# Cached attention: keys laid out transposed in HBM, and the output product moved ahead of the P turns

**Trace summary.** The page is one execution under the profiler, slowest core; times in us unless marked ns, Lnnn a source line. Parts: engine busy times, 40 slices in busy tenths (PEclk is TensorE's granted clock), DMA queues, the critical chain, the costliest instruction groups (busy, mean ns, idle before and its releaser), DMA issues. The chain is left out here.

```text
span 1310.4 us, 27879 instructions
## 1 busy us (share of the span) xinstructions
PE 1253.1 (96%) x7384; PEld 1088.9 (83%) x7384; DVE 902.4 (69%) x2265; ACT 668.3 (51%) x1888; POOL 826.9 (63%) x938
## 2 busy tenths in 40 slices
PE   5984999999999999999999999999999999999797
PEld 3763888888888888888888888888888888888686
DVE  4662777777777777777777777777777777777365
ACT  3221555555555555555555555555555555555221
POOL 1246677777777777777677777777777777775100
PEclk8996999999999999999999999999999999999899
DMA  8843443344333433343334433443444333431201
GB/s 294 280 159 115 101 107 96 98 107 110 105 107 110 106 104 105 97 98 110 106 105 107 110 106 104 105 99 96 110 102 110 105 110 106 103 106 38 71 26 41
DMA packets 76275, 143.22 MB, mean 109 GB/s; under 512 B 19410, under 2 KB 32602, under 8 KB 76258
## 3 DMA queue, kind: packets, MB, share of 16 engines
q1 hardware_dynamic: 61666, 103.15, 28.9%
q0 software_dynamic: 12288, 33.57, 8.9%
q10 hardware_dynamic: 2304, 6.29, 1.3%
HBM read 134.44 MB, written 8.53 MB: 109 GB/s over the span
## 5 line engine op out<-in xcount | busy, mean ns | idle before, releaser
L857 ACT ACTIVATE P<-P,nb,rstd 128x640 f32<-128x640 f32 x256 | 235.3, 920 | 322.9 <-DVE nb L947 316.5
L61 POOL DMA_INDIRECT raw<-in_kv,row_at x256 | 249.7, 975 | 114.9 <-issue 62.1
L941 DVE CUSTOM_DVE_ANT_0 P<-bank,mask 128x640 f32<-128x640 f32 x256 | 211.1, 824 | 128.5 <-PE bank L762 119.1
L848 ACT ACTIVATE pT_hi<-bank 128x512 fp32r<-128x512 f32 x320 | 179.0, 610 | 158.9 <-PE bank L779 158.9
L923 DVE TENSOR_TENSOR pT_lo<-bank,pT_hi 128x512 fp32r<-128x512 f32 x320 | 201.6, 675 | 1.3 <-ACT pT_hi L848 1.3
L779 PEld LDWEIGHTS bank<-ident,P 128*128 128x128 f32 x1280 | 146.4, 140 | 38.7 <-ACT P L857 21.7
L779 PE MATMUL bank<-ident,P 128*128 128x128 f32 x1280 | 174.3, 275 | 3.3 <-ACT P L857 3.3
L734 PE MATMUL b_q<-wg_hi,xT 128*128 (+1 forms) x512 | 138.3, 391 | 0.0
L786 PE MATMUL b_o<-pT_hi,v_hi 128*128 128x512 f32 x320 | 136.5, 427 | 1.6 <-DVE pT_lo L923 1.6
L786 PE MATMUL b_o<-pT_lo,v_hi 128*128 128x512 f32 x320 | 126.4, 395 | 0.0
L786 PE MATMUL b_o<-pT_hi,v_lo 128*128 128x512 f32 x320 | 125.7, 393 | 0.0
(11 more groups left out here) (190 smaller groups left out, 2681.7 us busy)
## 6 DMA issues: line engine op xcount, KB each, us to landing
xT<-x1T_dram SPq DMA_DIRECT2D x64, 512.0 KB, 3.7
wg_raw<-in_wg SPq DMA_DIRECT2D x71, 320.0 KB, 2.9
bc<-rden_dram SPq DMA_DIRECT2D x64, 256.0 KB, 3.9
mask<-mask_dram SPq DMA_DIRECT2D x64, 160.0 KB, 3.1
w_raw<-in_loraT SPq DMA_DIRECT2D x5, 1024.0 KB, 6.5
x1T_dram<-base_raw ACTq DMA_DIRECT2D x8, 512.0 KB, 2.9
raw<-in_kv,row_at POOLq DMA_INDIRECT x256
xT_raw<-in_xT SPq DMA_DIRECT2D x8, 256.0 KB, 7.1
```

The lines of the kernel that those rows point to most:

```text
L61: pool.indirect_dma_start(keep["kv"][:, slot, a].rearrange("p a d -> p (a d)"), None, rows, bass.IndirectOffsetOnAxis(ap=keep["row_at"][sl ...
L848: A.activation(pT_hi[:, k % NPT], bank[(k % 4) // 2][:, 512 * (k % 2):512 * (k % 2) + 512], ACT.Copy).then_inc(s_pth, 1)
L857: A.activation(P[:, h], P[:, h], ACT.Exp, bias=nb[:, h:h + 1], scale=rstd[:, par, h:h + 1], accum_out=den[:, h:h + 1]).then_inc(s_ex, 1)
L941: V.tensor_tensor_reduce(out=halves(P[:, h]), in0=bank[h % 2][:, :].rearrange("p (t n) -> p t n", t=2)[:, :, 0:NKEY // 2], in1=halves(mask ...
```

**Old kernel.**

| what | value |
| --- | --- |
| time, median of three runs | 1311.95 us |
| the profiled execution: time, span | 1312.16 us, 1310.4 us |
| PE, DVE, ACT, POOL busy (whole span) | 96%, 69%, 51%, 63% |
| granted TensorE clock, mean | 0.983 |
| one unit, between the P turns of two following units (in the timeline) | 17.2 us |
| ScalarE, one high part of P turns (L848) | 610 ns |
| VectorE, one low part of P turns (L923) | 675 ns |
| DMA share in one unit (617.2 to 634.4 us) | 0.38 |
| GpSimd, one issue of an indirect transfer (L61), four a unit | 975 ns |
| PE idle in the change from layer 0 to the attention | 14.5 us |

**Computes.**

```python
q = _rope(_rmsnorm(q, q_norm_w), pos)                # x @ Wq.T, (8, 128, 32, 128)
k = _rope(_rmsnorm(k, k_norm_w), pos)                # x @ Wk.T, (8, 128, 8, 128)
kc = k_cache[block_table].reshape(bsz, 512, HK, D)   # pages picked by a table
vc = v_cache[block_table].reshape(bsz, 512, HK, D)
k_all = jnp.concatenate([kc, k], axis=1)             # 640 keys
v_all = jnp.concatenate([vc, v], axis=1)
scores = jnp.einsum('bqhd,bkhd->bhqk', q, k_all) * SCALE
scores = jnp.where(valid, scores, -1e+30)
probs = jax.nn.softmax(scores, axis=-1)
o = jnp.einsum('bhqk,bkhd->bqhd', probs, v_all).reshape(bsz, seqlen, HQ * D)
return jnp.einsum('bse,de->bsd', o, Wo)
```

**Modification.**

- The host lays the cached keys out transposed inside a page, 128 head elements by 32 keys. SyncE loads each of a unit's 16 pages with a transfer of its own (128 rows of 128 bytes), at page numbers read from SBUF into registers. TensorE's four turns of cached keys are gone; ScalarE makes the high part and GpSimd the low part out of SBUF, in place of ScalarE and VectorE out of PSUM.
- The values come by one indirect transfer a unit in place of four; the keys are reordered to suit (key numbers of the mask too).
- TensorE does the output product of the unit before ahead of all P turns, and VectorE adds it to the sum ahead of the first low part of P turns.
- The loads of activations and masks are issued by ScalarE and not by SyncE. krot_b, one term of the rotated own key, stands in PSUM.
- In layer 0 the identity gets a semaphore of its own, and 32 page loads are issued by SyncE.

```diff
-def load_kv(nc, pool, t, keep, u, slot):
-
-    rows = t["kv"].rearrange("g o k n -> (g o k) n")
-    nc.gpsimd.tensor_copy(keep["row_at"][slot][:, :], keep["rows"][:, bass.ds(u * LT, LT)]).then_inc(keep["s_row"], 1)
+def page_numbers(nc, keep, u):
+
+    return nc.values_load_multi_w_load_instructions(
+        keep["pages"][0:1, bass.ds((u % B) * NPP, NPP)], engines=(mybir.EngineType.SP,), min_val=0, max_val=63)[1]
+
+
+def load_k(nc, sp, t, keep, u, slot, numbers, j0, j1):
+
+    for j in range(j0, j1):
+        src = t["kT"][bass.ds(u // B, 1), bass.ds(numbers[j], 1)]
+        sp.dma_start(keep["kT"][:, slot, PAGE * j:PAGE * j + PAGE], src.rearrange("g o d n -> (g o d) n")).then_inc(keep["s_k"][slot], 16)
+
+
+def by_row(k):
+
+    return k.rearrange("p (j a q) -> p a j q", a=LT, q=PR)
+
+
+def load_v(nc, pool, t, keep, u, slot):
+
+    rows = t["v"].rearrange("g o (k r) n -> (g o k) (r n)", r=LT)
+    nc.gpsimd.tensor_copy(keep["row_at"][slot][:, :], keep["rows"][:, bass.ds(u, 1)]).then_inc(keep["s_row"], 1)
     wait_alone(pool, keep["s_row_tick"], (keep["s_row"], u + 1))
-    for a in range(LT):
-        pool.indirect_dma_start(keep["kv"][:, slot, a].rearrange("p a d -> p (a d)"), None, rows,
-                                bass.IndirectOffsetOnAxis(ap=keep["row_at"][slot][:, a:a + 1], axis=0)).then_inc(keep["s_kv"][slot], 16)
+    pool.indirect_dma_start(keep["v"][:, slot].rearrange("p t d -> p (t d)"), None, rows,
+                            bass.IndirectOffsetOnAxis(ap=keep["row_at"][slot][:, :], axis=0)).then_inc(keep["s_v"][slot], 16)
...
+            sp.wait_ge(s_ids, 32)
+            sp.wait_ge(s_y, B - 1)
             sp.wait_ge(s_stT, 32)
             for u in range(2):
                 load_x1T(sp, dram, keep, u, u)
+            load_k(nc, sp, t, keep, 0, 0, page_numbers(nc, keep, 0), 0, NPP)
             next_x(B - 1, 1)
+            load_k(nc, sp, t, keep, 1, 1, page_numbers(nc, keep, 1), 0, NPP)
...
+            load_v(nc, pool, t, keep, 0, 0)
+            load_v(nc, pool, t, keep, 1, 1)
...
-        krot_b = sb("krot_b", [128, HD])
+        krot_b = b_kv[:, 2 * HD:3 * HD]
...
-                if more:
-                    wait_alone(sp, s_tick_sp, (s_qp, u + 1))
-                    load_x1T(sp, dram, keep, u + 2, par)
                 rden_out(u, par)
                 if more:
-                    load_mask(u + 2, par)
+                    numbers = page_numbers(nc, keep, u + 2)
                 rden_in(u, n == "first")
+                if more:
+                    wait_alone(sp, s_tick_sp, (s_kch, u + 1), (s_klo, u + 1))
+                    load_k(nc, sp, t, keep, u + 2, par, numbers, 0, NPP)
...
-                pe.wait_ge(s_kv[par], (u // 2) * 16 * LT + 16 * LT)
-                if not isinstance(u, int) or u > 0:
-                    pe.wait_ge(s_ya, u)
-                for k in range(LT):
-                    mm = PE.transpose(b_y[:, 128 * k:128 * k + 128], kv[:, par, k, 0], ident[:, :])
-                mm.then_inc(s_kcT, 1)
...
+                if not isinstance(u, int) or u > 0:
+                    pe.wait_ge(s_ya, u + 1)
...
-                pe.wait_ge(s_qkl, 3 * u + 3)
+                pe.wait_ge(s_klo, u + 1)
+                pe.wait_ge(s_qkl, 2 * u + 2)
                 scores(u, (0, 1))
                 if n != "last":
                     project_kv(u + 1, 1 - par)
                 scores(u, (2, 3))
                 if n != "last":
                     project_q(u + 1, 1 - par)
+                if n != "first":
+                    output(u - 1)
                 pe.wait_ge(s_ex, 4 * u + 4)
                 p_turn(u, 0)
                 p_turn(u, 1)
-                if n != "first":
-                    output(u - 1)
                 p_turn(u, 2)
                 p_turn(u, 3)
...
+            def cached_hi(u, par):
+                act.wait_ge(s_k[par], (u // 2) * 16 * NPP + 16 * NPP)
+                A.activation(kT_hi[:, 0:L].rearrange("p (a j q) -> p a j q", a=LT, q=PR), by_row(kT[:, par]), ACT.Copy).then_inc(s_kch, 1)
+
             def turned(u, par):
-                act.wait_ge(s_kcT, u + 1)
-                A.activation(kT_hi[:, 0:L], b_y[:, :], ACT.Copy).then_inc(s_kch, 1)
...
+            def loads(u, par):
+
+                wait_alone(act, s_tick_act, (s_qp, u + 1), (s_mx, 4 * u + 4))
+                load_x1T(act, dram, keep, u + 2, par)
+                load_mask(act, u + 2, par)
+
+            def unit(u, par, n, more=True):
                 for h in range(REP):
                     act.wait_ge(s_nb, 4 * u + h + 1)
                     A.activation(P[:, h], P[:, h], ACT.Exp, bias=nb[:, h:h + 1], scale=rstd[:, par, h:h + 1],
                                  accum_out=den[:, h:h + 1]).then_inc(s_ex, 1)
                     if h == 1 and n != "first":
                         out_hi(u - 1)
+                if more:
+                    loads(u, par)
                 if n != "last":
                     own(u + 1, 1 - par)
                 for k in range(KTILES):
                     p_hi(u, k)
+                    if k == 1 and n != "last":
+                        cached_hi(u + 1, 1 - par)
                 if n != "last":
                     turned(u + 1, 1 - par)
...
-                dve.wait_ge(s_kch, u + 1)
-                V.tensor_tensor(kT_lo[:, 0:L], b_y[:, :], kT_hi[:, 0:L].bitcast(F32), ALU.subtract).then_inc(s_qkl, 1)
...
                     rotate_q(u + 1)
+                if n != "first":
+                    add_y(u - 1)
                 p_lo(u, 0)
                 if n != "last":
                     rotate_k(u + 1, 1 - par)
                     finish_k(u + 1, 1 - par)
-                if n != "first":
-                    add_y(u - 1)
...
+            def cached_lo(u, par):
+                pool.wait_ge(s_kch, u + 1)
+                G.tensor_tensor(kT_lo[:, 0:L].rearrange("p (a j q) -> p a j q", a=LT, q=PR), by_row(kT[:, par]),
+                                kT_hi[:, 0:L].bitcast(F32).rearrange("p (a j q) -> p a j q", a=LT, q=PR), ALU.subtract).then_inc(s_klo, 1)
...
-                    wait_alone(pool, s_tick_pool, (s_kcT, u + 1), (s_vs, u + 1))
-                    load_kv(nc, pool, t, keep, u + 2, par)
+                    wait_alone(pool, s_tick_pool, (s_vs, u + 1))
+                    load_v(nc, pool, t, keep, u + 2, par)
                 if n != "first":
                     out_lo(u - 1)
                 if n != "last":
                     norms(u + 1, 1 - par)
                     add_q(u + 1)
-
+                    cached_lo(u + 1, 1 - par)
                     chunk(u + B, par, (u // B + 1) % 2, u if n == "body" else None)
                     values(u + 1, 1 - par)
...
-    kv = np.stack([a("L1_cond_k_cache"), a("L1_cond_v_cache")], 3)
-    kv = kv.transpose(2, 0, 1, 3, 4).reshape(HK, kv.shape[0], PAGE, 2 * HD)
...
+        "kT": a("L1_cond_k_cache").reshape(64, PR, LT, HK, HD).transpose(3, 0, 4, 2, 1).reshape(HK, 64, HD, PAGE),
+        "v": a("L1_cond_v_cache").transpose(2, 0, 1, 3),
...
         "tok": np.arange(S, dtype=np.float32).reshape(S, 1),
-        "keyno": np.arange(L, dtype=np.float32),
+        "keyno": np.arange(L, dtype=np.float32).reshape(S, LT).T.reshape(L),
+        "expert": np.arange(E0, dtype=np.float32),
```

More of the change, by code:

```diff
@@ L32 @@
 NPT = 4
+PR = PAGE // LT
 CH = WCOLS // B
@@ L96, in layer0 @@
         seq_ci = sb("seq_ci", [B, 1], I32)
-        pages = sb("page_no", [128, B * LT], I32)
-        pages_f = sb("page_f", [128, B * LT])
+        pages = sb("page_no", [128, B], I32)
+        pages_f = sb("page_f", [128, B])
         row_in = sb("row_in", [128, 1])
@@ L162, in layer0 @@
         s_ids = sem("l0_ids")
+        s_ident = sem("l0_ident")
         s_pages = sem("l0_pages")
@@ L226, in _ @@
             sp.dma_start(w_raw[0][:, HK2:KT], t["loraT"][bass.ds(first, 1), D // 2:D].rearrange("o (k p) n -> p (o k) n", p=128)).then_inc(s_w0[1], 16)
-            sp.dma_start(ident[:, :], t["ident"]).then_inc(s_const, 16)
+            sp.dma_start(ident[:, :], t["ident"]).then_inc(s_ident, 16)
             sp.dma_start(lg_raw[:, :, :], t["lgT"].rearrange("(k p) n -> p k n", p=128)).then_inc(s_low_w, 16)
             load_w(1)
-            sp.dma_start(iota8[:, :], rows(t["keyno"][0:E0], E0)).then_inc(s_const, 16)
+            sp.dma_start(iota8[:, :], rows(t["expert"], E0)).then_inc(s_const, 16)
             sp.dma_start(base_raw[:, :, :], t["baseT"].rearrange("(k p) n -> p k n", p=128)).then_inc(s_base, 16)
@@ L254, in next_x @@
                 load_wg(b, slot)
-            for q in range(4):
-                sp.dma_start(pages[32 * q:32 * q + 32, :], t["pages"][q:q + 1, :].to_broadcast([32, B * LT])).then_inc(s_pages, 16)
+            sp.dma_start(keep["pages"][:, :], t["pages"].rearrange("(o b) p -> o (b p)", o=1)).then_inc(s_ids, 16)
+            for j in range(NPP):
+                sp.dma_start(pages[PR * j:PR * j + PR, :], t["pages_by_row"][j:j + 1, :].to_broadcast([PR, B])).then_inc(s_pages, 16)
```

(71 more changed lines are left out.)

**Forecast.** The prediction took TensorE to bound the kernel, busy in nearly all of a 17.2 us unit. It summed 22 + 6 = 28 us gained, less 2 for a later x load, to 1286 us, range 1268 to 1304.

**Effect.** The edit saved 1.0% of the run time.

The changed kernel takes 1298.95 us (median of four runs, 1293.72 to 1300.79) against 1312.15 us for the kernel before (four runs, 1308.86 to 1312.42). The ratio is 0.9895, with a 95% interval from 0.9875 to 0.9916: about 13 us or 1% faster.

A forecast was written before the change was run, and what follows sets the result against it.

The forecast's parts named there:

- The turns of cached keys: TensorE, ahead of the next turn: removing them saves 0.43 us each unit, 28 us over 64, the most this part gives.
- The output product ahead of the P turns: TensorE, before the P turns: fills the 0.29 us wait for the exponentials, another 19 us if nothing else waits.
- The new order: Before pv: VectorE's low part is ready about 638.07 against 638.00, losing the second gain; 0.35 us gained a unit, 22 in all.
- The loads issued by ScalarE: ScalarE, in each unit: the moved loads are issued while the last exponential runs and should hardly show.
- The 2 us that the forecast took off: Whole-kernel sum: 2 us subtracted from the gain for a somewhat later x load.
- krot_b, one term of the rotated own key, in PSUM: Placing krot_b in PSUM: worth nothing that the prediction could size.
- About 6 us less at the end of layer 0: End of layer 0: GpSimd, with two indirect issues, ends near 102 instead of 109.03; about 6 us gained.
- The strongest way to slower: Key transfers, 2048 rows of 128 bytes a unit: at 98 ns each, over 18 us a unit, kernel near 1380; slower 0.14.

**Why the prediction was right about the way and twice too large.**

The forecast was 1286 us, a gain of 26 us; the measured time is inside the range (1268 to 1304 us), the measured gain half as large, 13 us. In the spans the 64 units gave 9.7 us where 22 were forecast; the end of layer 0 gave 4.4 us, where 6 were forecast and 2 taken off again; and the end of the kernel took 1.0 us back. The main cause of the outcome: TensorE lost 0.43 us of work a unit with the turns of cached keys, and 0.29 us of it was given back, because the output product now stands ahead of all P turns: ScalarE's and VectorE's work on them starts later than before, and TensorE waits for it (0.34 us a unit). A unit went from 17.22 to 17.08 us. With the output product put back between the P turns, and ScalarE's two load issues moved behind its third high part, a unit took 16.78 us and the kernel 1275.6 us, against 1298.95 us as changed.

- **The turns of cached keys bring 0.43 us a unit, 28 us at most.** Right. In the changed kernel the stretch from the fifth group of P turns to the turn of the key is 0.44 us shorter (0.87 to 0.43), and with the new wait gone and the loads late the whole unit is 17.22 - 16.78 = 0.44 us shorter.
- **The output product ahead of the P turns fills a wait of 0.29 us for the exponentials, 19 us.** This is the step that failed. The prediction counted 0.29 us as real and let the new wait ahead of the product with the values use them up. There was next to no such gain to be had. The 0.29 us stood before the weight load (PEld), which can wait while the matmuls in front of it still run. The matmuls of the projection followed each other at 0.23 us, and the P turns came 0.93 us after the last four of them had begun; that leaves 0.02 us. With the output product back in its old place the PEld wait returned (17.9 us in 62 waits), and the kernel was still 16 us faster.
- **The new order makes the first product with the values wait for VectorE's first low part.** Right, and sized well: 0.34 us of PEld wait a unit. The same move in the kernel before, with krot_b in PSUM, cost 0.29 us a unit and took the kernel from 1312.1 to 1331.7 us. Set against a gain that did not exist, it is a plain loss. The prediction let the output product start 0.29 us early, and so had the first product with the values only 0.07 us later in the unit than before, which left 0.35 us gained. The output product could not start early, the product with the values came 0.29 us later than before (4.80 us after the start of the stretch in place of 4.51), and 0.14 us were left.
- **The loads issued by ScalarE should hardly show.** Right for the change as made: moving the two issues behind the third high part left a unit at 17.08 us. The rotation of the queries did start later (VectorE stood idle for 1.87 us ahead of it in place of 1.45), but the first low part waited for the late P turns anyway. With the output product back in its old place the later issues were worth 0.07 us a unit (16.85 to 16.78). The 2 us that the forecast took off for a later load of activations did not show: between 130 and 1200 us no weight load or matmul of the changed kernel waits for a transfer.
- **krot_b, one term of the rotated own key, in PSUM is worth nothing that can be sized.** Wrong, though it didn't enter the sum. With krot_b back in SBUF the changed kernel took 1340.3 us, 41 us more: it would have been slower than before. VectorE's sum of two SBUF operands then runs into GpSimd's low part of the cached keys, which the change itself put there, and takes 1.02 us in place of 0.278. With krot_b in PSUM the same sum starts 0.4 us into the same instruction and is not held. So that the kernel came out faster at all rested on a piece that the prediction gave no worth: there its direction was right by luck. The Trainium skill, SBUF — State Buffer, section "Who interferes with whom", says that a VectorE instruction with two SBUF inputs contends with a GpSimd instruction that reads SBUF, and that the order of issue decides which of the two is blocked. The traces agree: the held sums (1.02 us here, 1.61 us in the kernel before with the output product ahead) started second and ended 0.14 and 0.15 us after GpSimd's instruction.
- **About 6 us less at the end of layer 0.** The mechanism was right: GpSimd issues two indirect transfers in place of eight and is done 6.6 us earlier, SyncE's page loads are out 0.5 us behind it, and the attention starts 6.5 us earlier. At the first reciprocal 4.4 us are left, since TensorE ran its first projections at a mean granted clock of 0.67 in place of 0.84 (7.2 us for 5.8) and those of the second unit's key and value in 2.20 us for 1.43 (0.60 in place of 1.00). The end of the kernel is 1.0 us longer.
- **The strongest way to slower: short transfers at 98 ns a packet.** It did not come. In the trace's records of packets the 131,072 packets of 128 bytes took 12.6 ns each on average, an eighth of that price: 1645 us in all, or 1.6 us a unit on each of the 16 DMA engines. The old rows and their queue went at the same time (GpSimd's queue fell from 8.9% to 4.6% of the engines' span, some 900 us less), and the DMA share of a unit stayed at 0.39 (0.38 before).

**What to carry to other kernels.**

Idle time before a weight load is not idle time of TensorE: before an order is changed to fill a wait, the starts of the matmuls on both sides have to show a gap. Independent work of the engine that sets the pace belongs behind the first pieces that other engines must work on, so that it hides their chain, and not in front of them. When work moves to GpSimd or in time, look at which VectorE operations with two SBUF operands it will now meet; here one operand in PSUM took the sum out of its way.

**What the runs showed of the hardware that was not expected.**

- A VectorE sum of two 128x128 SBUF operands took 1.02 us or 1.61 us where it started within a GpSimd subtraction on SBUF operands (1.27 and 1.54 us long); with one operand in PSUM it took 0.28 us within the same instructions. GpSimd's instructions kept their length. The kernel before shows the same on a small scale: its sum (337 ns, the median) starts in the last 0.2 us of GpSimd's sum of the rotated queries and ends 0.15 us after it:

```profile
636.71 1.28 POOL L1022 TENSOR_TENSOR rot_a<-rot_a,rot_b 128x512 f32<-128x512 f32 x1
...
637.80 0.34 DVE L912 TENSOR_TENSOR krot_a<-krot_a,krot_b 128x128 f32<-128x128 f32 x1
```

- In 1024 page loads with rows of 128 bytes a packet took 12.6 ns. SyncE's issues took 8.9 us for 16 of them (8.2 to 9.5), over half of a unit, and still did not hold up the unit.
- Ahead of ScalarE's next activation behind two load issues the engine stood idle for 0.30 us in the changed kernel ([0.30 <-issue]) and for 0.72 us where they stood between two high parts ([0.72 <-issue]).
